# Decoder layer with mixture of experts: the head stacks of both attentions made in halves

## The chip, the cores and the metric

The kernel runs on 1 core of one Trainium2 chip. The metric is the device time of one execution in microseconds (us), the median of several runs.

## The reference

For x of 16 batches x 256 rows x 512, the kernel computes

```
y  = layernorm(x) * w + b
x1 = layernorm(2x + causal_self_attention(y))         16 heads of 32
x2 = layernorm(x1 + cross_attention(q: x1, k and v: context, key mask))
out = layernorm(x2 + experts(x2))                     8 experts, each takes its top 512 rows
```

in float32. In the self attention q, k and v come from y by 512 x 512 matrices; in the cross attention every head of 32 has the same 32 x 32 matrices. Masked energies are set to -1e20 (the kernel adds -1e20). The experts are gelu networks 512 -> 2048 -> 512, weighted with the router's softmax value.

## The kernel before

The first part, `attention_phase`, does attention and both norms batch by batch; the second, `expert_phase`, does the routing and the experts and is not touched.

`attention_phase` writes the work of each engine out by hand. Every engine runs `body(i)` for i from -1 to 17 (`steps`, with a loop over i in the middle), and `body(i)` has two slots of 16 heads each: `slot(i, "self", fill_first)` for the self attention of batch i, then `slot(i, "cross", fill_second)` for the cross attention of batch i - 1. A position p of a slot issues the scores of head p + 2, the transposes of the softmax of head p, on every fourth position the product with v, and then `filler(i, p)`, which spreads the other matrix work over the positions: the k and q of the cross attention (`kx0`, `kx1`, and the transposed x1, `x1t0`, `x1t1`) early in the self slot, y's transposes late in it, the projections `q0`, `q1`, `k0`, `k1` of the next batch in the cross slot, and the output projections. Each such piece goes through one of three PSUM banks by the table `FILLS`, and two engines take it out: ScalarE its high part (`high_part`), VectorE its low part (`low_part`), which frees the bank (`fill_emptied`).

Scores are not taken from the projections as they lie. A float32 product is made of three passes, and the three are made one: for each head, high and low parts of q (and of k) are stacked on the 128 partitions (`qs`, `ks`). That is done by DMAs on SyncE's queue (SP), in `stack`: for q and k each, 4 parts x 4 groups of 32 partitions, so 32 DMAs for a stack of one batch, each of 32 rows of 1024 float32, from SBUF to SBUF:

```
for j, part in enumerate(order):
    for g in range(HG):
        sp.dma_start(
            dst[HD * j:HD * (j + 1), g, :, :].bitcast(F32),
            src[part][HD * g:HD * (g + 1), :, :].bitcast(F32)).then_inc(stacked[kind], 16)
```

The third index of `qs` and `ks` is h // 4, so that two of its four values are eight heads. TensorE waits for `stacked[kind]` ahead of head 0 of a slot (L401). A stack of the cross attention reads `kp` and `xt`, one of the self attention `qp` and `kp`; whoever writes these anew waits for the stack: ScalarE ahead of `kx0` (L843), GpSimd ahead of the split of y into `xt` (`split_y`, L939). GpSimd's body is a fixed list: widening of the reciprocal sums (`widen`) of each group of four heads, the roots of the three norms (`ln_root`), the two halves of `split_y`, `x1res`, and the context's split. SP's body is one too: second mask rows, x for the next batch (`xln`), the cross stack, x for the residual, two stores of x2, the logits, context and mask, the self stack. An instruction that waits there holds back all that stand behind it. The cross mask is added on TensorE by a product of `identb` and `maskb` (L407).

## Time and profile before

| | |
|---|---|
| runs | 2374.14 to 2383.47 us, median 2381.42 |
| the profiled execution: its own time | 2381.87 us |
| the profiled execution: its span | 2380.1 us |
| TensorE, matmuls | 2062.6 us busy (87% of the span) |
| TensorE, weight loads | 1535.1 us (64%) |
| VectorE | 1273.0 us (53%) |
| ScalarE | 1087.5 us (46%) |
| GpSimd | 372.6 us (16%) |
| DMAs of SP's queue | 96648 packets, 272.32 MB, 41.7% of 16 engines |

The profile is of one execution. Busy time is that of the instructions; semaphores, registers and the issuing of DMAs don't count. SPq is SP's queue: a row of it gives how long SP took to issue a DMA or a run of DMAs, not how long the bytes moved. Weight loads run beside the matmuls. A row with [a <-b] tells that the engine sat idle for a just before it, and that b released it. The granted clock is 1.00 at 2.4 GHz and 0.50 at 1.2 GHz.

### The profile page before, as it was taken

To read this page: it belongs to the slowest core of one execution; us is meant where nothing else is said; L and a number is where in the kernel's file an instruction comes from. 1 tells how busy PE (TensorE), PEld (TensorE's weight loads), DVE (VectorE), ACT (ScalarE), POOL (GpSimd) and SP (SyncE) were. 2 spreads that over 40 slices of the span, in tenths; PEclk is the share of its full clock that TensorE was granted. 3 is DMA by queue.
4 is the path that set the end of the run, shared out by engine and by line. 5 is a ranking of instruction groups with operands and counts; after the bars stand their busy time and mean duration, and the time that the engine had idled before them with its cause. 6 is when DMAs were issued, how large, how long until landed. Compare 5 with 4: busy or idle time off the path is not lost. (4 is left out here: it accounts for less than half of the span.)

```text
span 2380.1 us, 41913 instructions
## 1 busy us (share of the span) xinstructions
PE 2062.6 (87%) x13221; PEld 1535.1 (64%) x13311; DVE 1273.0 (53%) x2790; ACT 1087.5 (46%) x3081; POOL 372.6 (16%) x476
## 2 busy tenths in 40 slices
PE   3778898898898898898898897329999999999996
PEld 2556666666666665665665664128887887878885
DVE  1355566566466466565565565464435444444466
ACT  2454554555465465464465464103444434444442
POOL 1111211211211211211211211010101101011033
PEclk9989999999999999999999998659999999999998
DMA  5355546446446446446446443212424333244275
GB/s 155 96 125 135 128 120 140 120 119 147 113 119 151 109 119 152 108 121 151 108 124 147 109 111 91 96 53 72 146 89 128 101 132 93 87 130 143 88 228 183
DMA packets 103945, 290.98 MB, mean 122 GB/s; under 512 B 22088, under 2 KB 28616, under 8 KB 95304
## 3 DMA queue, kind: packets, MB, share of 16 engines
q1 hardware_dynamic: 96648, 272.32, 41.7%
q0 software_dynamic: 7232, 17.83, 2.8%
q8 instruction: 36, 0.59, 0.1%
q14 instruction: 29, 0.24, 0.0%
HBM read 122.16 MB, written 33.69 MB: 65 GB/s over the span
## 5 line engine op out<-in xcount | busy, mean ns | idle before, releaser
L806 ACT ACTIVATE pr<-head,nmax 128x256 f32<-128x256 f32 (+1 forms) x1024 | 452.6, 456 | 205.6 <-DVE nmax L647 170.8
L426 PE MATMUL head<-ident,pr 128*128 128x128 f32 x1792 | 296.0, 284 | 41.4 <-ACT pr L806 41.3
L655 DVE COPY pt<-head 128x512 f32<-128x512 f32 (+1 forms) x320 | 202.2, 632 | 143.8 <-PE outT L442 141.1
L410 PE MATMUL head<-ks_self,qs_self 128*128 128x256 f32 x512 | 173.7, 422 | 121.3 <-DMA ks_self<-kp_lo 108.9
L1537 ACT ACTIVATE h<-h,b1t 128x512 f32<-128x512 f32 x128 | 88.1, 688 | 403.2 <-PE h L1284 400.5
L1424 DVE TENSOR_TENSOR h_lo<-h,h_hi 128x512 fp32r<-128x512 f32 x128 | 88.8, 693 | 331.1 <-ACT h_hi L1541 331.1
L410 PEld LDWEIGHTS head<-ks_self,qs_self 128*128 128x128 f32 x512 | 92.4, 202 | 235.5 <-issue 151.1
L426 PEld LDWEIGHTS head<-ident,pr 128*128 128x128 f32 x1792 | 208.7, 145 | 54.5 <-ACT pr L806 53.1
L643 DVE TENSOR_REDUCE nmax<-head 128x2 f32<-128x512 f32 x256 | 175.2, 684 | 117.5 <-PE head L410 116.8
L806 ACT ACTIVATION_READ_ACCUMULATOR pr<-head,nmax 128x1 f32 x1024 | 216.1, 211 | 0.0
L1254 PE MATMUL y<-w_hi,h_hi 128*128 128x512 f32 x512 | 205.6, 402 | 0.5
L1284 PE MATMUL h<-fxt_hi,w_hi 128*128 128x512 f32 x512 | 201.1, 393 | 1.4 <-DVE fxt_lo L1413 1.4
L1284 PE MATMUL h<-fxt_lo,w_hi 128*128 128x512 f32 x512 | 200.2, 391 | 0.0
L1284 PE MATMUL h<-fxt_hi,w_lo 128*128 128x512 f32 x512 | 200.1, 391 | 0.0
L1254 PE MATMUL y<-w_hi,h_lo 128*128 128x512 f32 x512 | 199.8, 390 | 0.0
L1254 PE MATMUL y<-w_lo,h_hi 128*128 128x512 f32 x512 | 199.5, 390 | 0.0
L935 POOL COPY rspread<-rinv 128x256 f32<-128x256 f32 x128 | 51.2, 400 | 789.0 <-DVE rinv L659 789.0
L821 ACT COPY rsb<-outT 128x256 f32<-128x256 f32 x128 | 47.8, 373 | 267.5 <-PE outT L451 266.9
L646 DVE TENSOR_REDUCE nmax<-head 128x1 f32<-128x128 f32 x256 | 72.8, 285 | 174.7 <-PE head L414 174.5
L410 PE MATMUL head<-ks_cross,qs_cross 128*128 128x256 f32 x512 | 152.9, 381 | 14.5 <-DMA qs_cross<-xt_lo 14.5
L465 PE MATMUL fill<-wo,ot_self 128*128 128x512 f32 x256 | 143.9, 682 | 0.0
L815 ACT COPY pt<-head 128x384 f32<-128x384 f32 (+1 forms) x192 | 99.9, 520 | 79.7 <-PE head L426 77.0
(225 smaller groups left out, 4301.8 us busy)
## 6 DMA issues: line engine op xcount, KB each, us to landing
w1raw<-in_w SPq DMA_DIRECT2D x32, 1024.0 KB, 5.7
w2raw<-in_w SPq DMA_DIRECT2D x32, 1024.0 KB, 4.9
qs_self<-qp_hi SPq DMA_DIRECT2D x128, 128.0 KB, 2.4
qs_self<-qp_lo SPq DMA_DIRECT2D x128, 128.0 KB, 2.4
ks_self<-kp_hi SPq DMA_DIRECT2D x128, 128.0 KB, 2.4
ks_self<-kp_lo SPq DMA_DIRECT2D x128, 128.0 KB, 2.4
ks_cross<-kp_hi SPq DMA_DIRECT2D x128, 128.0 KB, 2.4
ks_cross<-kp_lo SPq DMA_DIRECT2D x128, 128.0 KB, 2.4
```

The source lines that it names most:

```text
L410: last = nc.tensor.matmul(s[:, t * T:(t + 1) * T], qs[kind][:, h % HG, h // HG, t * P:(t + 1) * P], ks[kind][:, h % HG, h // HG, :], start ...
L426: last = nc.tensor.transpose(hb[h % HG][:, col:col + P], pr[h % 2][:, t * T + k * P:t * T + (k + 1) * P], ident[:])
L465: last = nc.tensor.matmul(ps[:, :], ot[kind][:, c, t * P:(t + 1) * P], w[:, c, :], start=c == 0, stop=c == C - 1)
L643: last = nc.vector.tensor_reduce(nmax[:, h, :], s[:, :].rearrange("p (t k) -> p t k", t=TT), AX.X, ALU.max, negate=True)
L646: nc.vector.tensor_reduce(nmax[:, h, 0:1], s[:, 0:P], AX.X, ALU.max, negate=True)
L655: nc.vector.tensor_copy(pt[h % HG][:, 0:w], hb[h % HG][:, 0:w]).then_inc(copied[False], 1)
L806: last = nc.scalar.activation(pr[h % 2][:, t * T:t * T + w], hb[h % HG][:, t * T:t * T + w], ACT.Exp, bias=nmax[:, h, t:t + 1], accum_out= ...
L815: nc.scalar.copy(pt[h % HG][:, 0:w], hb[h % HG][:, 0:w]).then_inc(copied[True], 1)
L1254: last = nc.tensor.matmul(yp[s][:, :], hp[k][a][:, s * P:(s + 1) * P], w2[g % 2][x][:, m, :], start=f == 0 and n == 0, stop=f == FC - 1 an ...
L1284: last = nc.tensor.matmul(hps[k][:, :], w1[g % 2][a][:, c, m * P:(m + 1) * P], xt[x][:, c, :], start=c == 0 and n == 0, stop=c == C - 1 an ...
L1424: nc.vector.tensor_tensor(hp[f % 2][1][:], h[:, :], hp[f % 2][0][:].bitcast(F32), ALU.subtract).then_inc(h_split, 1)
L1537: nc.scalar.activation(h[:, :], hps[f % 2][:, :], ACT.Gelu_apprx_tanh, bias=b1t[:, e, f:f + 1]).then_inc(gelu, 1)
```

## The change

- `stack` becomes `stack_half`: one name (kx0, kx1, x1t0, x1t1 or q0, k0, q1, k1) at a time, as soon as that one's bank is emptied; each DMA has 32 rows of 512 float32, 16 DMAs a name. A stack has two semaphores, one for heads 0 to 7 and one for heads 8 to 15, and TensorE waits for the first ahead of head 0 and for the second ahead of head 8.
- The projections run in the order q0, k0, q1, k1 (before: q0, q1, k0, k1), on TensorE, ScalarE and VectorE alike.
- x for the layer's first norm is loaded behind the cross stack, one batch further ahead; its statistics on VectorE stand at positions 3 and 4 (before: 5 and 6).
- GpSimd takes x2's root ahead of the split of y, and both halves of the split behind the third widening; x2's second statistics are one position earlier. Each half of the split waits for its half of the cross stack.
- ScalarE's waits for the stacks are per half too: kx0 and kx1 for the halves of the self stack, q and k likewise.
- The loop over i ends one iteration earlier, and that iteration is written out.
- The mask of the cross attention is on TensorE in both kernels.

```diff
@@ -49,7 +49,7 @@
 FIRST, LAST = -1, B + 1
-LOOP = (3, B - 1)
+LOOP = (3, B - 2)
 
@@ -76,8 +76,8 @@
     ("logit", "post", 2, "whole"),
-    ("q0", "qkv", 0, "split"), ("q1", "qkv", 1, "split"),
-    ("k0", "qkv", 0, "split"), ("k1", "qkv", 2, "split"),
+    ("q0", "qkv", 0, "split"), ("k0", "qkv", 1, "split"),
+    ("q1", "qkv", 0, "split"), ("k1", "qkv", 2, "split"),
     ("wo0", "wo", 0, "sum"), ("wo1", "wo", 1, "sum"),
@@ -238,7 +238,7 @@
         ld_mask = sem("ld_mask")
-        stacked = {k: sem(f"stacked_{k}") for k in ("self", "cross")}
+        stacked = {k: [sem(f"stacked_{k}{n}") for n in range(2)] for k in ("self", "cross")}
         stored_x2 = sem("stored_x2")
@@ -327,32 +327,33 @@
             sp.wait_ge(wsplit, 4)
-
-            def stack(kind, i, b):
-                q = (qp if kind == "self" else xt, qs[kind], (0, 1, 0, 1))
-                k = (kp, ks[kind], (0, 0, 1, 1))
-                for (src, dst, order), last in ((q, "q1"), (k, "k1")) if kind == "self" else ((k, "kx1"), (q, "x1t1")):
-                    was_emptied(sp, i, last[:-1] + "0")
-                    was_emptied(sp, i, last)
-                    for j, part in enumerate(order):
-                        for g in range(HG):
-                            sp.dma_start(
-                                dst[HD * j:HD * (j + 1), g, :, :].bitcast(F32),
-                                src[part][HD * g:HD * (g + 1), :, :].bitcast(F32)).then_inc(stacked[kind], 16)
+            sp.dma_start(xln[:, :, :], io["x"][0].rearrange("(t p) d -> p t d", p=P)).then_inc(ld_x, 16)
+
+            def stack_half(kind, i, name):
+
+                dst, order = (ks[kind], (0, 0, 1, 1)) if name[0] == "k" else (qs[kind], (0, 1, 0, 1))
+                src = kp if name[0] == "k" else qp if kind == "self" else xt
+                n = int(name[-1])
+                was_emptied(sp, i, name)
+                for j, part in enumerate(order):
+                    for g in range(HG):
+                        sp.dma_start(
+                            dst[HD * j:HD * (j + 1), g, 2 * n:2 * n + 2, :].bitcast(F32),
+                            src[part][HD * g:HD * (g + 1), 2 * n:2 * n + 2, :].bitcast(F32)).then_inc(stacked[kind][n], 16)
 
...
                     sp.dma_start(maskraw[:, :], io["mask"][i - 1, P:T]).then_inc(ld_mask, 16)
-                if have["qkv"]:
-                    src = io["x"][i + 1].rearrange("(t p) d -> p t d", p=P)
-                    if has_use(i - 1, "yt1"):
-                        filled(sp, i - 1, "yt1")
-                    sp.dma_start(xln[:, :, :], src).then_inc(ld_x, 16)
                 if have["prep"]:
                     hold(sp, scored, heads_before(i, "self"))
-                    stack("cross", i, i - 1)
+                    for name in ("kx0", "kx1", "x1t0", "x1t1"):
+                        stack_half("cross", i, name)
+                if has_use(i + 1, "yt1"):
+                    src = io["x"][i + 2].rearrange("(t p) d -> p t d", p=P)
+                    filled(sp, i, "yt1")
+                    sp.dma_start(xln[:, :, :], src).then_inc(ld_x, 16)
                 if have["wo"]:
@@ -379,7 +380,8 @@
                         hold(sp, scored, heads_before(i, "self") + H)
-                    stack("self", i, i + 1)
+                    for name in ("q0", "k0", "q1", "k1"):
+                        stack_half("self", i, name)
 
@@ -394,11 +396,11 @@
                 s = hb[h % HG]
-                if h == 0:
-                    b = i if kind == "self" else i - 1
-                    pe.wait_ge(stacked[kind], (b + 1) * 2 * HG * HG * 16)
-                    if kind == "cross":
-                        pe.wait_ge(mask_done, (b + 1) * TT)
+                b = i if kind == "self" else i - 1
+                if h % (H // 2) == 0:
+                    pe.wait_ge(stacked[kind][h // (H // 2)], (b + 1) * 2 * HG * HG * 16)
+                if h == 0 and kind == "cross":
+                    pe.wait_ge(mask_done, (b + 1) * TT)
                 four_back = (i, kind, h - HG) if h >= HG else at(i, kind, h - HG)
@@ -590,9 +592,9 @@
                     if p in (4, 5, 6):
-                        projection(i, "q1", ((0,), (1, 2), (3,))[p - 4])
+                        projection(i, "k0", ((0,), (1, 2), (3,))[p - 4])
                     if p in (6, 7, 8):
-                        projection(i, "k0", ((0,), (1, 2), (3,))[p - 6])
+                        projection(i, "q1", ((0,), (1, 2), (3,))[p - 6])
                     if p in (9, 10):
@@ -716,10 +718,10 @@
                     low_pair(i, "x1t", p - 5, xt)
-                if p in (5, 6) and have["qkv"]:
-                    if p == 5:
+                if p in (3, 4) and have["qkv"]:
+                    if p == 3:
                         dve.wait_ge(ld_x, 16 * (i + 2))
-                    ln_stats("y", xln, i + 1, p - 5)
+                    ln_stats("y", xln, i + 1, p - 3)
                 if p == 7 and have["qkv"]:
@@ -730,9 +732,9 @@
                     add_x2(i, t)
-                if p in (9, 12) and have["post"]:
-                    was_emptied(dve, i, f"wox{(p - 9) // 3}")
-                    ln_stats("x2", x2, i - 2, (p - 9) // 3)
+                if p in (9, 11) and have["post"]:
+                    was_emptied(dve, i, f"wox{(p - 9) // 2}")
+                    ln_stats("x2", x2, i - 2, (p - 9) // 2)
                 if p == 13 and have["post"]:
@@ -741,10 +743,10 @@
                     nc.vector.tensor_tensor(bdqk[1][:], bdraw[:, 0, :], bdqk[0][:].bitcast(F32), ALU.subtract).then_inc(wsplit, 1)
-                if p in (4, 7) and have["qkv"]:
-                    low_pair(i, "q", (p - 4) // 3, qp)
-                if p in (9, 11) and have["qkv"]:
-                    low_pair(i, "k", (p - 9) // 2, kp)
+                if p in (4, 9) and have["qkv"]:
+                    low_pair(i, "q", p // 9, qp)
+                if p in (7, 11) and have["qkv"]:
+                    low_pair(i, "k", p // 11, kp)
                 if p == 14 and have["wo"]:
@@ -839,8 +841,8 @@
                 if p in (1, 2) and have["prep"]:
-                    if p == 1 and has_use(i - 1, "k1"):
-                        act.wait_ge(stacked["self"], (i + 1 if within(i, 0, B) else B) * 2 * HG * HG * 16)
+                    if has_use(i - 1, "k1"):
+                        act.wait_ge(stacked["self"][p - 1], (i + 1 if within(i, 0, B) else B) * 2 * HG * HG * 16)
                     high_part(i, f"kx{p - 1}", pair(kp[0], p - 1))
@@ -879,14 +881,14 @@
                                          bias=bs[:, 0:1]).then_inc(frees("logit"), 1)
-                if p in (4, 7) and have["qkv"]:
-                    if p == 4 and not have["prep"] and i >= 0:
-                        act.wait_ge(stacked["self"], (i + 1) * 2 * HG * HG * 16)
-                    high_part(i, f"q{(p - 4) // 3}", pair(qp[0], (p - 4) // 3))
-                if p in (9, 11) and have["qkv"]:
-                    if p == 9 and have["prep"]:
-                        act.wait_ge(stacked["cross"], i * 2 * HG * HG * 16)
-                    high_part(i, f"k{(p - 9) // 2}", pair(kp[0], (p - 9) // 2))
+                if p in (4, 9) and have["qkv"]:
+                    if have["self"]:
+                        act.wait_ge(stacked["self"][p // 9], (i + 1) * 2 * HG * HG * 16)
+                    high_part(i, f"q{p // 9}", pair(qp[0], p // 9))
+                if p in (7, 11) and have["qkv"]:
+                    if have["prep"]:
+                        act.wait_ge(stacked["cross"][p // 11], i * 2 * HG * HG * 16)
+                    high_part(i, f"k{p // 11}", pair(kp[0], p // 11))
 
@@ -938,8 +940,8 @@
 
-                if k == 0 and have_prep(i):
-                    hold(pool, stacked["cross"], i * 2 * HG * HG * 16)
+                if have_prep(i):
+                    hold(pool, stacked["cross"][k], i * 2 * HG * HG * 16)
                 was_emptied(pool, i, f"yt{k}")
@@ -961,13 +963,12 @@
                     widen(i, "self", 1)
+                if have["post"]:
+                    ln_root("x2", i - 2)
+                if have["self"]:
+                    widen(i, "self", 2)
                 if have["qkv"]:
                     split_y(i, 0)
-                if have["self"]:
-                    widen(i, "self", 2)
-                if have["post"]:
-                    ln_root("x2", i - 2)
-                if have["qkv"]:
                     split_y(i, 1)
@@ -987,7 +988,8 @@
                     if have["prep"] and not have["qkv"]:
-                        hold(pool, stacked["cross"], i * 2 * HG * HG * 16)
+                        for n in range(2):
+                            hold(pool, stacked["cross"][n], i * 2 * HG * HG * 16)
                     nc.gpsimd.tensor_copy(xt[0][:, :, :], ctxt[:, :, :]).then_inc(ctx_high, 1)
```

SP's queue in the loop body, ahead of and in the cross stack. Before (kp and xt hold k and q of the cross attention, in high and low parts; ISA and REGISTER_ALU rows are register arithmetic and waits):

```order
L347 DMA maskraw<-in_mask 128x256
L161 ISA
L352 ISA [waits fill_full0]
L352 DMA xln<-in_x 128x2x512
L161 ISA
L161 ISA [waits scored]
L161 ISA [waits fill_emptied0]
L339 DMA ks_cross<-kp_hi 32x1024 [waits fill_emptied1]
L339 DMA ks_cross<-kp_hi 32x1024 x7
L339 DMA ks_cross<-kp_lo 32x1024 x8
L161 REGISTER_ALU
L161 REGISTER_ALU [waits fill_emptied0]
```

With the change:

```order
L348 ISA [waits mask_done]
L348 DMA maskraw<-in_mask 128x256
L161 ISA
L161 ISA [waits scored]
L340 DMA ks_cross<-kp_hi 32x512 [waits fill_emptied0]
L340 DMA ks_cross<-kp_hi 32x512 x7
L340 DMA ks_cross<-kp_lo 32x512 x8
L161 ISA
L340 DMA ks_cross<-kp_hi 32x512 [waits fill_emptied1]
L340 DMA ks_cross<-kp_hi 32x512 x7
L340 DMA ks_cross<-kp_lo 32x512 x8
L161 REGISTER_ALU
```

x's load has gone from ahead of the stack, and the first issue waits for one bank in place of two; each row of DMAs has 512 elements where it had 1024, and what were the 16 DMAs of k are now two groups of 16.

GpSimd in the loop body, from y's root to y's split. Before (xtf is y transposed, xt its high and low parts, which the cross stack reads first; vare_x and rstd_x are x2's here):

```order
L161 REGISTER_ALU
L935 COPY rspread<-rinv 128x256 [waits spread,inverted]
L161 ISA
L161 ISA [waits stacked_cross]
L944 CAST xt_hi<-xtf 128x512 [waits fill_emptied0]
L161 ISA
L946 TENSOR_TENSOR xt_lo<-xtf,xt_hi 128x512 [waits y_high]
L161 REGISTER_ALU
L935 COPY rspread<-rinv 128x256 [waits spread,inverted]
L161 REGISTER_ALU
L927 TENSOR_SCALAR vare_x<-mv_x 128x2 [waits aggr_x2]
L929 TENSOR_TENSOR rstd_x<-vare_x,half 128x2 [waits root_x2]
```

With the change:

```order
L161 REGISTER_ALU
L937 COPY rspread<-rinv 128x256 [waits spread,inverted]
L161 REGISTER_ALU
L929 TENSOR_SCALAR vare_x<-mv_x 128x2 [waits aggr_x2]
L931 TENSOR_TENSOR rstd_x<-vare_x,half 128x2 [waits root_x2]
L161 REGISTER_ALU
L937 COPY rspread<-rinv 128x256 [waits spread,inverted]
L161 ISA
L161 ISA [waits stacked_cross0]
L946 CAST xt_hi<-xtf 128x512 [waits fill_emptied0]
L161 ISA
L948 TENSOR_TENSOR xt_lo<-xtf,xt_hi 128x512 [waits y_high]
```

The root of x2 and the third widening now stand ahead of the split, which waits for the first half of the cross stack alone; the split's second half waits for the second.

## Rows read from the trace of the kernel before

**Rows 1.** Waits of the whole span (engine line, releaser: us in total, times, longest)

```profile
PE head L410 <- DMA ks_self<-kp_lo: 108.9, 16, 17.9
...
PE head L426 <- ACT pr L806: 41.3, 51, 2.3
...
POOL xt_hi L944 <- DMA qs_cross<-xt_lo: 136.6, 14, 11.5
```

**Rows 2.** Windows of one iteration and of its two slow places

```profile
core 0: us, PE busy (x) PEld busy (x) DVE busy (x) ACT busy (x) POOL busy (x), PEclk, DMA share, GB/s
567.00:655.80 88.80, 80.29 (x561) 56.79 (x565) 51.75 (x117) 47.11 (x168) 15.40 (x22) 0.94 0.52 127
...
646.70:653.50 6.80, 5.19 (x15) 3.37 (x15) 2.52 (x6) 2.10 (x9) 0.00 (x0) 0.50 0.12 28
...
605.50:611.00 5.50, 5.50 (x42) 4.19 (x42) 2.13 (x5) 3.72 (x14) 2.90 (x3) 0.69 0.15 38
```

**Rows 3.** TensorE ahead of the self heads (start, us, engine line op names)

```profile
641.11 1.88 PE L465 MATMUL fill<-wo,ot_self 128*128 128x512 f32 x4
648.31 0.79 PE L410 MATMUL head<-ks_self,qs_self 128*128 128x256 f32 x2 [5.32 <-DMA ks_self<-kp_lo]
```

**Rows 4.** Three engines between self and cross heads

```profile
597.27 0.62 POOL L944 CAST xt_hi<-xtf 128x512 fp32r<-128x512 f32 x1 [9.38 <-DMA qs_cross<-xt_lo]
...
598.03 1.27 POOL L946 TENSOR_TENSOR xt_lo<-xtf,xt_hi 128x512 fp32r<-128x512 f32 x1
...
600.80 2.22 DVE L675 TENSOR_SCALAR x<-x,mv_x,rstd_x 128x512 f32<-128x512 f32 x2 [2.52 <-POOL rstd_x L929]
...
604.55 0.55 PE L426 MATMUL head<-ident,pr 128*128 128x128 f32 x3 [1.95 <-ACT pr L806]
```

**Rows 5.** SP's queue through one iteration

```profile
574.78 4.98 SPq L339 DMA_DIRECT2D ks_cross<-kp_hi  x8
...
585.16 2.41 SPq L339 DMA_DIRECT2D qs_cross<-xt_hi  x4
...
592.70 2.49 SPq L339 DMA_DIRECT2D qs_cross<-xt_lo  x4
...
618.54 0.36 SPq L378 DMA_DIRECT2D maskraw<-in_mask  x1
```

**Rows 6.** The first two stack issues, and windows at and inside the stack

```profile
574.78 1.16 SPq L339 DMA_DIRECT2D ks_cross<-kp_hi  x2
...
574.78:575.90 1.12, 1.05 (x5) 0.58 (x5) 1.12 (x4) 0.02 (x1) 0.00 (x0) 1.00 0.00 0
...
588.00:592.00 4.00, 4.00 (x40) 2.86 (x29) 3.25 (x10) 2.30 (x9) 0.00 (x0) 1.00 0.89 202
```

**Rows 7.** SP's queue: small loads at the start, a store of x2

```profile
8.77 5.41 SPq L327 DMA_DIRECT2D bdraw<-in_wx  x12
...
609.63 0.40 SPq L367 DMA_DIRECT2D x_rows<-x  x1
```

**Rows 8.** TensorE's first q0 product, VectorE's low part of q0

```profile
610.05 0.36 PE L496 MATMUL fill<-xt_hi,wq_hi 128*128 128x256 f32 x1
...
618.12 0.69 DVE L680 TENSOR_TENSOR qp_lo<-fill,qp_hi 128x512 fp32r<-128x512 f32 x1 [1.52 <-ACT qp_hi L825]
```

**Rows 9.** Start-up and the last two cross slots: VectorE, TensorE, SP

```profile
100.19 0.69 DVE L680 TENSOR_TENSOR qp_lo<-fill,qp_hi 128x512 fp32r<-128x512 f32 x1 [1.27 <-ACT qp_hi L825]
...
1398.30 0.98 PE L410 MATMUL head<-ks_cross,qs_cross 128*128 128x256 f32 x2 [3.35 <-DMA qs_cross<-xt_lo]
...
1436.83 4.96 SPq L339 DMA_DIRECT2D ks_cross<-kp_hi  x8
...
1458.93 0.98 PE L410 MATMUL head<-ks_cross,qs_cross 128*128 128x256 f32 x2 [11.13 <-DMA qs_cross<-xt_lo]
```

## The prediction

> **What bounds the kernel now.** I read the waits of the whole span first, then the SP queue and TensorE in time order around the two places that stood out, then windows for clock and DMA share.
>
> The waits show one large transfer wait on TensorE: 108.9 us until ks_self's last stack has landed, and 41.3 us until ScalarE's pr; GpSimd waits 136.6 us for qs_cross [rows 1]. The span has three stretches: start-up, a regular attention stretch, and the experts, which the change leaves alone. One regular iteration (567.0 to 655.8) lasts 88.8 us; TensorE is busy for 80.29 of it at a mean clock of 0.94, and the DMA engines are busy for 0.52 [rows 2]. So this is a TensorE-paced loop with two holes:
>
> - **Before the self heads.** TensorE finishes wo1's first products at 643.0 and waits 5.32 us for ks_self [rows 3]. From 646.7 to 653.5 the granted clock is 0.50 (the 1.2 GHz level) [rows 2]; TensorE works again from 648.31, so 5.2 us at half rate, 2.6 us lost. Together 7.9 us.
> - **Between self and cross heads.** GpSimd's y split starts at 597.27, when the qs_cross stack has landed; the root of x2 is queued behind it; VectorE waits 2.52 us for that root, and TensorE 1.95 us in the end [rows 4]. The clock is then 0.69 on average over 5.5 us, 1.7 us lost [rows 2]. Together 3.7 us.
>
> If both holes closed and nothing else came, an iteration would last 88.8 - 11.6 = 77.2 us.
>
> **What the stacks cost on SP.** A stack is 32 DMAs of 128 KB. Sixteen issues take 585.16 - 574.78 = 10.38 us, the hold between groups included [rows 5], a pitch of 0.635 us each. The change keeps each transfer's 32 rows, halves the row from 1024 to 512 elements, and doubles the count: 64 DMAs per stack and 128 per iteration, where there were 64. Everything turns on one question: **is the 0.635 us the price of an instruction or of its bytes?**
>
> - For the instruction: in 574.78 to 575.90 two issues have been made (1.16 us for the pair, so the second is almost over) and the DMA engines have moved nothing, share 0.00 [rows 6]. The first pitch is thus paid before a byte moves. In mid-stack (588 to 592) the engines' share is 0.89 and not full [rows 6].
> - For the bytes: 12 DMAs of 4 KB with 32 rows took 5.41 us, 0.451 each, and a single 512 KB store from one SBUF side 0.40 us [rows 7]. Small transfers with one SBUF side are cheaper.
>
> The lower bound for the new pitch is the 0.45 of that row, the upper is 0.635. I take 0.635: the nearest row is the stack DMA itself, with the same two SBUF sides and the same 32 rows, and its pitch is there before data moves; the 512 KB store at 0.40 says that bytes alone do not make an issue long.
>
> The Trainium skill, SBUF — State Buffer (Door 1: The DMA port swizzle), says that partitions 0 to 31 reach 8 of 16 ports, about 218 GB/s. By that rule 128 KB take 0.60 us, the stack is bound by its ports, and a half would take 0.30. The measured rate of 202 GB/s in rows 6 fits it, the two issues ahead of any byte do not; by the rule the first rival below is what happens.
>
> **The sum for one iteration, at 0.635.** SP now works in a ring with the others; s is the issue of kx0's first DMA.
>
> 1. kx0, kx1, x1t0, x1t1: 4 x 10.38, less the last hold (0.3): s+41.2.
> 2. The last one lands and GpSimd starts its cast 2.08 us after the issue's end (595.19 to 597.27) [rows 4, 5]; cast and subtraction last to 599.30, 2.03 us [rows 4]: s+45.3. The second half of y's split must wait for x1t1, since it overwrites what those DMAs read. Queued behind it on GpSimd are the widening of the last self group and x1res; TensorE waits for it at cross head 1, with the q projection.
> 3. From TensorE's first q0 product (610.05) to the end of SP's second mask load (618.90) and 0.3 for a hold, 9.2 us; q0's low part is out by 618.81 [rows 5, 8]: s+54.5. x's load, x2's two stores and the logits lie in this stretch or beside the split and cost nothing more.
> 4. q0, k0, q1, k1: 41.2: s+95.7. Their projections come every 5 to 7 us, SP needs 10.38 each, so none is waited for.
> 5. Loop step, mask load and holds to the next kx0: bounds 0.65 (one issue and one hold) and 2, I take 1.3: s+97.0.
>
> So SP's round takes 97.0 us where TensorE needs 77.2. The difference shows as three new stalls: ScalarE at self head 2 (kp's second half may be overwritten only when k1's stack has landed; the exponentials are queued behind that wait, and TensorE's transposes wait for those), TensorE at the first cross head (x1t0 is the third group on the queue, landed at s+32.6), and TensorE at y's split. Part 3 is TensorE's pace right behind a stall: it costs nothing more or 2.6 us, as at the self stack; I take 1.0. **An iteration lasts 98.0 us instead of 88.8.**
>
> **The whole.** Iteration 0 has the first self stack behind running heads: q0 is out at 100.9 [rows 9], and 41.2 + 1.3 later, at 143.6, the first cross stack starts. Fourteen rounds of 98.0 bring the fifteenth to 1515.6, its first cross head to 1548.2; it was at 1398.3 [rows 9]: +150. The last iteration has no projections to hide its stack: now 32 DMAs lie between kx's start (1436.83) and the first head (1458.93) [rows 9], afterwards 48, 32.6 us, less some 1.8 by which kx0 may start ahead of kx1: +8.7. Sum +158. The experts stay. Against the profiled execution's own 2381.9 us (its span is 2380.1) that is **2540 us**, and the median of the runs, 2381.4, gives the same. Per 10 ns of pitch the sum moves by 128 x 14 + 64 + 96 = 1952 issues, 19.5 us; it is even at a pitch of 0.554.
>
> Edits that cost nothing: the new order of q0, k0, q1, k1 and its banks (each part still has its own two heads of slack); x's load behind the cross stacks (it lands half an iteration ahead of y's statistics, even two heads earlier as they now are). x2's root ahead of the split closes the second hole, but with SP as the bound that is given away to step 2. The mask on TensorE is in both kernels: nothing.
>
> **Rivals.**
>
> - **Bytes set the pitch: faster.** The new pitch is 0.45 or less. Then x1t0 lands 48 x 0.45 + 2 = 23.6 us after s, 9 us earlier than above, split and stacks are never late, SP's round is 74 us and TensorE's 77.2 bounds. 14 x 11.6 = 162 less: 2220 us, to 2276 with part of it lost. For it: 0.451 in rows 7, and the rate of 202 GB/s [rows 6]. Against it: the pitch ahead of the first byte. It decides below 0.50. Chance 0.15.
> - **In between.** The pitch is a part per instruction and a part per byte: halfway, 0.54, SP's round is 86 us, and the whole 2355; from 0.554 down to 0.50 it is faster (2382 to 2276), from 0.554 up to 0.62 slower (2382 to 2510). Chance 0.10 for the faster part, 0.03 for no change, 0.10 for the slower.
> - **As forecast**, a pitch of 0.62 to 0.65, with the price of the clock at either end: 2510 to 2575. Chance 0.62.
>
> A measurement of this kernel can tell 0.5% (12 us) from no change. Faster by more 0.25, within it 0.03, slower 0.72. The range leaves out the whole of the first rival and the lowest piece of the second, 0.18, and 0.02 above: 2320 to 2575. The likeliest case's own range is 2510 to 2575.
>
> **What would show it.** In the new profile: stack DMAs of 64 KB whose groups of 16 still take about 10.4 us on SP, an SP queue with no gap from q0 to the next x1t1, a DMA share of about half of 0.89 within a stack, 98 us per iteration. TensorE's 5.3 us for ks_self gone, waits for qs_cross and for xt_lo of y's split in its place, ScalarE idle ahead of kp_hi; VectorE's wait for x2's root gone. The prediction is wrong if a group of 16 takes under 8.9 us (0.554 each), or if the groups are as long as I say and TensorE still does not wait.

## The result, and the profile after

The change makes the kernel slower: **2540.76 us** (2539.42 to 2550.02, 4 runs) against 2378.62 (2374.14 to 2383.47, 4 runs), a ratio of 1.069 with a 95% interval of 1.0654 to 1.0725. (The median of before that stands further up, 2381.42, is that of three of these four runs.) The profiled execution is the longest of the four: 2550.02 us, its span 2548.3, so it is 168 us longer than that of before.

SP's queue through one round of the changed kernel (start, us, engine line op names, count), to be held against [rows 5]:

```profile
644.33 4.97 SPq L340 DMA_DIRECT2D ks_cross<-kp_hi  x8
...
654.55 4.95 SPq L340 DMA_DIRECT2D ks_cross<-kp_hi  x8
...
664.73 2.41 SPq L340 DMA_DIRECT2D qs_cross<-xt_hi  x4
...
682.42 2.50 SPq L340 DMA_DIRECT2D qs_cross<-xt_lo  x4
...
699.15 2.44 SPq L340 DMA_DIRECT2D qs_self<-qp_hi  x4
...
734.83 5.02 SPq L340 DMA_DIRECT2D ks_self<-kp_lo  x8
740.60 0.34 SPq L348 DMA_DIRECT2D maskraw<-in_mask  x1
```

A run of eight takes 4.97 us, as it did with rows twice as long, though each transfer now carries half the bytes. From kx0 to kx1 it is 654.55 - 644.33 = 10.22 us, before 10.38 for the same sixteen issues. The queue is in a stack from 644.33 to 684.92 and from 699.15 to 739.85, and the next round follows at once.

The window of that round with one inside its stack, and the same 97 us of the kernel before (busy us of each engine with its count, the granted clock, the DMA engines' share, GB/s):

```profile
644.30:741.30 97.00, 81.76 (x558) 58.99 (x564) 50.66 (x116) 47.51 (x167) 15.34 (x22) 0.90 0.45 116
648.40:652.40 4.00, 4.00 (x37) 3.14 (x36) 3.33 (x12) 3.04 (x11) 1.28 (x3) 0.70 0.41 99
```

```profile
644.30:741.30 97.00, 84.54 (x571) 59.83 (x578) 54.27 (x122) 49.20 (x176) 15.41 (x22) 0.92 0.50 123
```

The change gets through one iteration in it, 558 matmul rows, where before 561 took 88.8 us [rows 2]. The DMA engines are less busy than they were, 0.45 in place of 0.50, and inside a stack they move 99 GB/s where they moved 202 [rows 6], while SP issues without a gap. So inside a stack it is the issuer that is at its limit, and not the transfer path. Between the two stacks, from 684.92 to 699.15, SP for the most part waits for the other engines.

Where the waits now are, over the whole span (total us, times, longest); the first, the second and the last answer to [rows 1]:

```profile
POOL xt_hi L946 <- DMA qs_cross<-xt_lo: 230.3, 28, 12.8
...
PE head L428 <- ACT pr L808: 132.2, 38, 10.1
...
ACT kp_hi L827 <- DMA ks_self<-kp_lo: 117.1, 15, 10.9
PE head L412 <- DMA qs_cross<-xt_lo: 93.8, 16, 20.7
...
PE fill L498 <- POOL xt_lo L948: 46.7, 14, 3.9
...
PE head L412 <- DMA ks_self<-kp_lo: 35.1, 3, 15.5
```

TensorE's wait for ks_self has fallen from 108.9 us to 35.1, all of it in the start-up (15.46, 9.33 and 10.26 us, the last at 130.8). In its place stand three waits per iteration. TensorE in time order through the round:

```profile
645.92 0.90 PE L428 MATMUL head<-ident,pr 128*128 128x128 f32 x3 [7.56 <-ACT pr L808]
676.30 0.99 PE L412 MATMUL head<-ks_cross,qs_cross 128*128 128x256 f32 x2 [4.26 <-DMA qs_cross<-xt_lo]
688.72 0.58 PE L498 MATMUL fill<-xt_hi,wq_hi 128*128 128x256 f32 x1 [3.14 <-POOL xt_lo L948]
```

The first names ScalarE, but ScalarE itself was held. Its row just before, and GpSimd's ahead of the third wait:

```profile
644.47 0.59 ACT L827 CAST kp_hi<-fill 128x512 fp32r<-128x512 f32 x1 [7.17 <-DMA ks_self<-kp_lo]
```

```profile
686.57 0.61 POOL L946 CAST xt_hi<-xtf 128x512 fp32r<-128x512 f32 x1 [8.13 <-DMA qs_cross<-xt_lo]
```

All three go back to SP: kp may be overwritten only when the last self group has landed, x1t0 is third on the queue, and y's split follows the last group. Together 7.56 + 4.26 + 3.14 = 14.96 us of stall, where TensorE had 5.32 + 1.95 [rows 3, 4].

### The profile page after: what moved, and what is told of

The parts are those of the page before. It is cut to its first block and busy times, and to the rows that moved or that the text cites. A ratio compares the mean times of both kernels' runs of the same rounds, so it can differ in the third digit from the quotient of the medians.

```text
span 2548.3 us, 42681 instructions
## 1 busy us (share of the span) xinstructions
PE 2102.1 (82%) x13221; PEld 1576.3 (62%) x13311; DVE 1260.2 (49%) x2790; ACT 1093.7 (43%) x3081; POOL 371.4 (15%) x476
## 5 line engine op out<-in xcount | busy, mean ns | idle before, releaser
L428 PE MATMUL head<-ident,pr 128*128 128x128 f32 x1792 | 305.2, 290 | 132.4 <-ACT pr L808 132.2
L428 PEld LDWEIGHTS head<-ident,pr 128*128 128x128 f32 x1792 | 217.0, 149 | 141.8 <-ACT pr L808 140.6
L1426 DVE TENSOR_TENSOR h_lo<-h,h_hi 128x512 fp32r<-128x512 f32 x128 | 88.8, 694 | 331.4 <-ACT h_hi L1543 331.4
L412 PE MATMUL head<-ks_cross,qs_cross 128*128 128x256 f32 x512 | 164.1, 404 | 93.9 <-DMA qs_cross<-xt_lo 93.8
L412 PE MATMUL head<-ks_self,qs_self 128*128 128x256 f32 x512 | 181.1, 437 | 35.7 <-DMA ks_self<-kp_lo 35.1
L510 PE MATMUL fill<-wv,xtf 128*128 128x512 f32 x256 | 157.2, 703 | 0.0
L817 ACT COPY pt<-head 128x384 f32<-128x384 f32 (+1 forms) x192 | 99.6, 519 | 93.1 <-PE head L428 93.0
L682 DVE TENSOR_TENSOR kp_lo<-fill,kp_hi 128x512 fp32r<-128x512 f32 x64 | 44.1, 689 | 180.7 <-ACT kp_hi L827 180.6
```

What stands on the lines that cost most here:

```text
L412: last = nc.tensor.matmul(s[:, t * T:(t + 1) * T], qs[kind][:, h % HG, h // HG, t * P:(t + 1) * P], ks[kind][:, h % HG, h // HG, :], start ...
L428: last = nc.tensor.transpose(hb[h % HG][:, col:col + P], pr[h % 2][:, t * T + k * P:t * T + (k + 1) * P], ident[:])
L510: last = nc.tensor.matmul(ps[:, :], xtf[:, c, t * P:(t + 1) * P], wv[:, c, :], start=c == 0, stop=c == C - 1)
L817: nc.scalar.copy(pt[h % HG][:, 0:w], hb[h % HG][:, 0:w]).then_inc(copied[True], 1)
L1426: nc.vector.tensor_tensor(hp[f % 2][1][:], h[:, :], hp[f % 2][0][:].bitcast(F32), ALU.subtract).then_inc(h_split, 1)
```

## Experiments

Two theories stand against each other. **Issues**: SP pays about 0.635 us per instruction for a copy from SBUF to SBUF, whatever its size, so 128 issues take 81.3 us, and with some 16 us in which SP waits for the others or does other work, the ring is one of 97 us. **Bytes**: the pitch is the transfer's, and the loss comes from another part of the change (the order of the projections, of GpSimd, the waits for halves).

### The disputed price by itself

The kernel before, with bursts of four DMAs of 32 rows ahead of its first stack, each burst waited for; row lengths 1024, 512 and 32 float32:

```diff
+            for w_ in (1024, 512, 32):
+                for r in range(12):
+                    sp.dma_start(row(v["cross"], 32 * (r % 4), 32, w_), rows_in[32 * (r % 4):32 * (r % 4) + 32, 0:w_]).then_inc(probed, 16)
...
+            for n_, w_ in ((32, 1024), (32, 512), (32, 32), (128, 1024)):
+                for r in range(3):
+                    for g in range(4 if n_ == 32 else 1):
+                        sp.dma_start(row(x1res, 32 * g, n_, w_), row(v["cross"], 32 * g, n_, w_)).then_inc(probed, 16)
...
+                    sp.wait_ge(probed, m)
```

> The kernel before with extra DMAs on SP ahead of the first stack, in bursts of four: rows of 1024, 512 and 32 float32 on 32 partitions, first from HBM to SBUF, then the same from SBUF to SBUF, at last three single ones of 128 partitions x 1024 from SBUF to SBUF. Theory (an issue has a price of its own, set by what kind of copy it is): the SBUF-to-SBUF bursts of four take about 2.5 us at all three row lengths (0.63 each), the HBM bursts about 1.8 (0.45 each), both whatever the row. Rival (bytes set the pitch): the SBUF bursts take 2.5 us at 1024, 1.3 to 1.8 at 512, and 1.3 or less at 32, and the HBM bursts shrink with the row too. The single ones of 128 partitions: 0.53 by the theory, up to 2 by the rival.

SP's queue, bursts of four: from HBM with rows of 1024 and of 32, then from SBUF to SBUF with rows of 1024, 512 and 32:

```profile
17.78 1.71 SPq L337 DMA_DIRECT2D v_cross<-in_x  x4
...
45.81 1.70 SPq L337 DMA_DIRECT2D v_cross<-in_x  x4
...
48.73 2.52 SPq L344 DMA_DIRECT2D x1res<-v_cross  x4
...
65.79 2.41 SPq L344 DMA_DIRECT2D x1res<-v_cross  x4
...
80.56 2.41 SPq L344 DMA_DIRECT2D x1res<-v_cross  x4
```

Rows of 4 KB and rows of 128 B cost the same: 2.52 and 2.41 us for four, and the second burst with rows of 4 KB, at 53.05, took 2.41 as well. (Of the nine bursts from SBUF to SBUF one was longer, the first with rows of 2 KB, 2.90 us.) With HBM on one side it is 1.71 and 1.70. So the size does not count over a factor of 32, the kind of copy does. In a burst the first issue is the short one, 0.51 us in the last burst, and the next ones start 0.63 to 0.64 us apart (81.11, 81.75, 82.38), with rows of 128 B: that is the pitch of the stacks. The three single copies of 128 partitions, 512 KB each, kept SP for 0.53, 0.51 and 0.47 us, where 0.53 was expected by the issues and up to 2 by the bytes. This also accounts for the row on which the faster rival stood: the 0.451 of [rows 7] fits the price of a load from HBM, and small copies from SBUF to SBUF aren't cheap.

What stays open: all stack DMAs of all kernels here have 32 rows. A price per row in place of one per instruction would look the same in them; against it stand only the three copies of 128 rows, each issued by itself.

### Half the bytes with the same count

The kernel before; each stack DMA copies half the row. **Half of the stacking is left out**, and heads 8 to 15 use the operands of heads 0 to 7, so the arithmetic has the same amount:

```diff
-                                dst[HD * j:HD * (j + 1), g, :, :].bitcast(F32),
-                                src[part][HD * g:HD * (g + 1), :, :].bitcast(F32)).then_inc(stacked[kind], 16)
+                                dst[HD * j:HD * (j + 1), g, 0:2, :].bitcast(F32),
+                                src[part][HD * g:HD * (g + 1), 0:2, :].bitcast(F32)).then_inc(stacked[kind], 16)
...
-  qs[kind][:, h % HG, h // HG, t * P:(t + 1) * P], ks[kind][:, h % HG, h // HG, :],
+  qs[kind][:, h % HG, h // HG % 2, t * P:(t + 1) * P], ks[kind][:, h % HG, h // HG % 2, :],
```

> The kernel before with the same 32 DMAs per stack, but each moves only the first half of its row (heads 0 to 7), and the scores of heads 8 to 15 are computed from the stacks of heads 0 to 7, so that half of the stacking is left out. Theory (price per issue): groups of 16 still take 10.3 us on SP, TensorE still waits 5.3 us for ks_self, and the time stays within 1% of before, 2379 us. Rival (bytes set the pitch): groups of 16 take 5 to 7.5 us, the wait is gone, 7.9 us less in 14 iterations, 2270 us.

Measured: 2339.64 us (2332.99 to 2341.96), ratio 0.9828 (0.9812 to 0.9844). SP's queue, the wait, and two windows:

```profile
566.43 4.96 SPq L339 DMA_DIRECT2D ks_cross<-kp_hi  x8
...
576.77 2.40 SPq L339 DMA_DIRECT2D qs_cross<-xt_hi  x4
```

```profile
PE head L410 <- DMA ks_self<-kp_lo: 100.2, 16, 17.5
```

```profile
637.48:723.01 85.53, 77.88 (x564) 55.57 (x564) 51.71 (x116) 47.02 (x167) 15.39 (x22) 0.98 0.30 83
637.40:640.80 3.40, 3.23 (x12) 2.62 (x13) 1.93 (x5) 1.74 (x8) 0.00 (x0) 0.51 0.00 0
```

The pitch did not move: sixteen issues in 10.34 us with half the bytes, in the stack itself, beside all the other work. The expectation for the time was missed, though: within 1% was expected, and it is 1.7% faster. The wait for ks_self shrank by only 8.7 us in all, by my reading because a smaller transfer lands 0.4 us sooner (2.0 us after its issue in place of 2.4). Per iteration the gain is 3.3 us (85.5 against 88.8), and most of it is clock: the low level is granted for one stretch of 3.40 us, where the kernel before has it for 6.8 us after the self wait and part of 5.5 us after the cross one [rows 2]. Why the clock is so much better was not settled: the earlier landing, the halved traffic and the operands that heads 8 to 15 share with heads 0 to 7 all came with this edit.

### The root of x2 ahead of y's split

The kernel before with this part of the change alone: x2's root and the third widening stand ahead of y's split on GpSimd, and VectorE takes x2's second statistics at position 11 in place of 12 (a line that the extract below leaves out). The stacks are whole, as they were:

```diff
+                if have["post"]:
+                    ln_root("x2", i - 2)
+                if have["self"]:
+                    widen(i, "self", 2)
                 if have["qkv"]:
                     split_y(i, 0)
-                if have["self"]:
-                    widen(i, "self", 2)
-                if have["post"]:
-                    ln_root("x2", i - 2)
-                if have["qkv"]:
                     split_y(i, 1)
```

> The kernel before with one part of the change alone: x2's root and the third widening ahead of y's split on GpSimd, x2's second statistics one position earlier. Theory (SP has room here, so the second hole of 3.7 us counts): 14 x 3.7 = 52 us less, 2327 us, VectorE's wait of 2.52 us for rstd_x and TensorE's 1.95 us gone. Rival (the gap is filled by the next wait, since the first self-to-cross transposes depend on other late work): no change, 2379 us.

Measured: 2331.72 us (2326.94 to 2334.49), ratio 0.9788 (0.9773 to 0.9804). The waits and one iteration:

```profile
PE head L410 <- DMA ks_self<-kp_lo: 107.7, 16, 17.8
...
PE head L426 <- ACT pr L806: 16.3, 40, 1.5
```

```profile
629.70:715.00 85.30, 78.76 (x564) 55.88 (x564) 51.80 (x116) 46.98 (x167) 15.57 (x22) 0.96 0.53 132
```

This part of the change is good: the second hole closes, 3.5 us per iteration against the 3.7 that the prediction counted for it (2332 us, where 2327 was expected), and the wait for ks_self stays.

### Whole copies and half copies, stack by stack

Three kernels from the changed one, with its orders and banks. `stack_whole` waits for both banks and issues full rows:

```diff
+            def stack_whole(kind, i, name):
+                was_emptied(sp, i, name + "0")
+                was_emptied(sp, i, name + "1")
+                for j, part in enumerate(order):
+                    for g in range(HG):
+                        sp.dma_start(
+                            dst[HD * j:HD * (j + 1), g, :, :].bitcast(F32),
+                            src[part][HD * g:HD * (g + 1), :, :].bitcast(F32)).then_inc(stacked[kind][0], 16)
```

Both stacks whole, 64 issues per iteration:

> The changed kernel with the stacks whole again (32 DMAs of 1024-element rows, each stack behind both of its banks), all other edits kept: order q0, k0, q1, k1, x behind the cross stack, root ahead of the split. Theory (the count of issues costs the time): q's stack must wait for q1, now at position 9, so it starts some 5.7 us later and TensorE waits about 11 us for ks_self where it waited 5.3; the root gives 3.7 back; 2400 us, with 2380 to 2420. Rival (the new order and the moved x load cost the time): 2500 us or more.

The cross stack whole, the self stack in halves, 96 issues:

> The changed kernel with halves for the self stack alone: the cross stack is whole again (32 DMAs), so 96 issues per iteration where the change has 128 and the kernel before 64. Theory (SP's issues in a ring with the others): the ring now runs over ScalarE's wait at self head 2 for k1's landing: from there 42 us to q0's first issue, 41.2 us of issues, 1.8 us of landing, 85 us per iteration, 1 more for the low clock; against 88.8 of before 14 x 2.8 to 3.8 less, 2325 to 2340 us. Rival (halves are slow as such, by contention or short rows, in proportion to their number): half of the change's loss, 2460 us.

The self stack whole, the cross stack in halves, 96 issues:

> The changed kernel with halves for the cross stack alone (64 issues), the self stack whole (32): again 96 per iteration. Theory (place on the queue decides): y's split waits for x1t1, the last of 64 issues, about 10 us later than TensorE could use it, and the self stack follows it and is waited for as before or longer (about 11 us, since q1 comes late): 95 to 101 us per iteration, 2465 to 2550 us. Rival (the count alone decides): as with halves for the self stack alone, 96 issues either way.

| stacks (cross, self) | issues | median us | ratio (95%) |
|---|---|---|---|
| whole, whole | 64 | 2402.38 | 1.0078 (1.0058 to 1.0098) |
| whole, halves | 96 | 2350.57 | 0.9869 (0.9853 to 0.9886) |
| halves, whole | 96 | 2586.48 | 1.0854 (1.0836 to 1.0872) |
| halves, halves (the change) | 128 | 2540.76 | 1.069 (1.0654 to 1.0725) |

The first of them settles the part of the order of projections: with the count back at 64 everything else of the change together costs 0.8%, not 7% (x2's root, worth 2.1% by itself, included). 2402 us is also what was expected. What costs is a longer self wait; waits of the whole span, both stacks whole:

```profile
PE head L424 <- DMA ks_self<-kp_lo: 189.6, 16, 20.7
```

It is about 11 us per iteration, by my reading since q's issues can start only when q1 is out, and q1 now comes after k0.

The last two of the three say that the count alone does not tell the time: with 96 issues each, one is faster than before, the other slower than the change itself. The waits of halves for cross and whole for self:

```profile
PE head L424 <- DMA ks_self<-kp_lo: 189.8, 16, 20.7
...
PE head L424 <- DMA qs_cross<-xt_lo: 84.6, 16, 20.5
...
PE fill L510 <- POOL xt_lo L960: 62.9, 14, 5.5
```

Both kinds of wait are paid in full, the self one of a whole stack and the cross ones of a doubled stack, and an iteration takes 101.8 us on average. I had expected 2465 to 2550 us, so this one was missed; I had not added them up as they stand. The self stack in halves and the cross stack whole has neither; what it has is one wait of the change (waits of the whole span):

```profile
PE head L440 <- ACT pr L820: 132.0, 40, 9.7
```

That is ScalarE at self head 2: kp's second half may be overwritten only when k1, last on the queue, has landed. SP now has slack, 21.3 us between its cross stack and its self stack. The iteration is the expected one (85.3 us against 85 and 1 for the clock), but the time is not: 2350.57 us lies above the 2325 to 2340 expected. The start-up is missing in that sum: the first cross stack starts at 151.65, 14.0 us later than in the kernel before (137.68), much as in the change (151.05).

### k's second half ahead of q's

The starting point is the kernel with the cross stack whole and the self stack in halves. SP issues k1 ahead of q1, and k gets semaphores of its own, which ScalarE waits for ahead of kx0 and kx1:

```diff
-                    for name in ("q0", "k0", "q1", "k1"):
+                    for name in ("q0", "k0", "k1", "q1"):
...
-                        act.wait_ge(stacked["self"][p - 1], (i + 1 if within(i, 0, B) else B) * 2 * HG * HG * 16)
+                        act.wait_ge(stacked_k[p - 1], (i + 1 if within(i, 0, B) else B) * HG * HG * 16)
```

> As the run with halves for the self stack alone, but SP issues q0, k0, k1, q1, and q and k have semaphores of their own, so that ScalarE's wait for kp ends with k1, 10.3 us earlier. Theory (the ring over ScalarE's wait binds): that ring falls to 75 us, and the one over the cross stack (whole, 20.6, landing, 16 us to q0's issue, 41.2, 1.3) takes over with 81 to 82 us: 14 x 7 less than before, 2275 to 2290 us, faster than both kernels. Rival (SP's total of issues alone counts, not where the queue is waited for): the same as with q0, k0, q1, k1.

Measured: 2292.8 us, ratio 0.9626 (0.961 to 0.9642), 81.2 us per iteration on average. The iteration is as expected (81 to 82), the time 3 us above the 2275 to 2290 expected; here too the first cross stack starts late, at 148.40. The stall at self head 2 is gone; a smaller one is left, on VectorE ahead of the mask, which SP loads behind q1:

```profile
638.40 0.30 DVE L721 TENSOR_SCALAR maskb<-maskraw 128x256 bf16<-128x256 int32 x1 [3.42 <-DMA maskraw<-in_mask]
```

The same edit in the changed kernel, with its 128 issues:

> The changed kernel with one edit: SP issues q0, k0, k1, q1, and k's stacks have semaphores of their own, so that ScalarE's wait at self head 2 ends with k1, 10.3 us earlier. The same edit took 58 us off where the cross stack was whole. Theory (in the changed kernel SP's round of 128 issues binds, and it is the same in any order): 97 to 98 us per iteration as before the edit, 2530 to 2550 us; the stall at self head 2 goes and comes back in full at the cross heads and at y's split. Rival (each of the three stalls costs by itself): 14 times the 7.7 us of self head 2 less, 2430 us.

Measured: 2544.62 us, ratio 1.0693 (1.0669 to 1.0717), so nothing gained. Its waits over the whole span, and TensorE's two in one round:

```profile
PE head L414 <- DMA qs_cross<-xt_lo: 157.3, 16, 20.7
PE head L417 <- DVE pt L662: 60.8, 31, 6.3
PE fill L503 <- POOL xt_lo L953: 46.5, 14, 3.7
```

```profile
640.63 0.50 PE L417 MATMUL head<-ks_self,qs_self 128*128 128x256 f32 x2 [2.72 <-DVE pt L662]
...
668.94 0.60 PE L414 MATMUL head<-maskb,identb 128*128 128x512 bf16 x1 [8.48 <-DMA qs_cross<-xt_lo]
```

The stall at self head 2 has gone and come back at two other places: about 4 us of it at the first cross head (8.48 where it was 4.26; 93.8 us in all before and 157.3 now), and 2.72 us at the self heads, where VectorE waits for the mask that SP loads behind q1. At y's split, where the expectation also put a part of it, nothing came (46.7 and 46.5). The three stalls of a round are 8.48, 2.72 and 3.64 us, 14.84 together, where the change had 14.96, and a round is 97.8 us. This is the test of the ring: where SP bounds, a stall cured elsewhere moves to the next places that wait for SP.

### Fewer issues

From the kernel of 2292.8 us: k whole between the two halves of q, and the projections in the order q0, k0, k1, q1 on TensorE, ScalarE and VectorE. 32 issues for the cross stack, 48 for the self one:

```diff
-    ("q1", "qkv", 0, "split"), ("k1", "qkv", 2, "split"),
+    ("k1", "qkv", 0, "split"), ("q1", "qkv", 2, "split"),
...
-                    for name in ("q0", "k0", "k1", "q1"):
-                        stack_half("self", i, name)
+                    stack_half("self", i, "q0")
+                    stack_whole("self", i, "k")
+                    stack_half("self", i, "q1")
```

> As the run with q0, k0, k1, q1, with k's self stack whole again (16 issues of 1024-element rows behind k1) and q's in two halves around it; the projections too run in the order q0, k0, k1, q1 on all engines. 80 issues per iteration: self 48, cross 32. Theory (the ring of SP's issues binds until it is shorter than TensorE's own 77.2 us): the self stack needs 31 us where it needed 41, q1's half still lands ahead of self head 8, and the round over the cross stack falls to 71 us: TensorE's pace is left, 77 to 79 us per iteration, 2220 to 2250 us. Rival (what is left in the loop is not SP): as with q0, k0, k1, q1 in halves, 2293 us.

Measured: **2220.44 us** (2217.81 to 2221.86), ratio 0.9325 (0.9308 to 0.9342), faster than both kernels. One iteration, and its SP queue at the end of the self stack:

```profile
600.00:677.50 77.50, 75.91 (x567) 54.47 (x566) 51.65 (x117) 47.07 (x167) 15.57 (x22) 1.00 0.58 146
```

```profile
645.92 4.96 SPq L353 DMA_DIRECT2D ks_self<-kp_hi  x8
...
663.64 2.50 SPq L341 DMA_DIRECT2D qs_self<-qp_lo  x4
666.90 0.34 SPq L361 DMA_DIRECT2D maskraw<-in_mask  x1
670.62 4.99 SPq L353 DMA_DIRECT2D ks_cross<-kp_hi  x8
```

The clock is 1.00 throughout, TensorE is busy for 75.91 of 77.50 us, and SP now waits for the others (3.4 us between the mask and the next stack). The stacks move the same bytes per iteration as before. Against the kernel of 2292.8 us two things differ, 16 issues fewer and k1 projected ahead of q1. There SP issued its self stack without a gap for 40.6 us, so it did not wait for a projection; here the stretch is 32.5 us. That points to the issues, but no run has the order of the projections alone. Against the kernel before, the root of x2 is in it too, worth 50 us by itself.

## Why the prediction held

The forecast was 2540 us; the median is 2541, the profiled execution, against which the sum was made, 2550. So the sum is 10 us short in the execution that can be taken apart, and the closeness of the median is partly luck: the profiled execution of before was above its median by 3 us, that of the change by 9.

- **The pitch, 0.635.** Held: sixteen issues take 10.22 us at half the bytes in the changed kernel and 10.34 in the kernel before with half rows, where they took 10.38 whole, and by itself the pitch is the same down to rows of 128 B. The rivals of bytes and of the middle are refuted. The Trainium skill, SBUF — State Buffer (Door 1: The DMA port swizzle), gives about 218 GB/s for partitions 0 to 31; an estimate from that is 0.30 us for a half. Here it took 0.63. Since copies of 4 KB have the same pitch as those of 128 KB, that the latter come out near the page's rate looks like a coincidence of sizes.
- **The ring.** Counted from s = 644.33: the four groups are issued at s+40.6 (predicted 41.2); y's split lets TensorE go at s+44.4 (45.3); q0's first issue stands at s+54.8 (54.5); k1's last ends at s+95.5 (95.7); the next round starts at s+96.9 (97.0). The forecast had 1.0 us more for the clock, 98.0. The nine rounds from 449.0 to 1328.2 last 97.7 on average: each stack takes 40.6 or 40.7 us, a little less than the 41.2 of the sum, and the stretch between the stacks 14.2 to 15.8, more than its 13.3. Over all fourteen, from s at 151.0 to s at 1525.0, it is 98.1 each, because of the second, the third and the last (99.4, 102.5 and 99.6 us), in which SP's issues take longer (42.2 and 43.3 us for the stacks of the third). So 98.1 against 98.0 is closer than the terms are.
- **The three stalls** came where they were put, 7.56, 4.26 and 3.14 us, and x2's root no longer holds VectorE. In the kernel before that edit is worth 50 us by itself; that it gains nothing where SP bounds follows from the ring, and was not run by itself.
- **The term that was mis-sized is the start-up.** "q0 is out at 100.9" was taken over from the kernel before, though the change halves the first stack too. The changed one has it at 109.1. The first self slot had waited once, 17.92 us ahead of head 0; now it waits twice. TensorE's rows in the changed kernel, heads 0 and 8 of batch 0:

```profile
63.74 0.79 PE L412 MATMUL head<-ks_self,qs_self 128*128 128x256 f32 x2 [15.46 <-DMA ks_self<-kp_lo]
84.47 0.80 PE L412 MATMUL head<-ks_self,qs_self 128*128 128x256 f32 x2 [9.33 <-DMA ks_self<-kp_lo]
```

  That is 24.8 us in place of 17.9. The second half of the first stack has nothing to hide behind either; I had priced the last stack for this, and not the first. The first cross stack then starts at 151.0, 7.4 us after the 143.6 of the forecast (whose terms, 100.9, 41.2 and 1.3, make 143.4), and fourteen rounds that are 0.1 longer each add up to the rest of the 9.4 us by which the fifteenth is late.
- **The last stack.** 32.0 us from kx's start (1594.75) to the first head, predicted 32.6; the growth is 69.33 - 60.63 = 8.7 us, as predicted. TensorE's last two first cross heads, which answer to [rows 9]:

```profile
1557.42 0.99 PE L412 MATMUL head<-ks_cross,qs_cross 128*128 128x256 f32 x2 [7.16 <-DMA qs_cross<-xt_lo]
...
1626.75 0.99 PE L412 MATMUL head<-ks_cross,qs_cross 128*128 128x256 f32 x2 [20.74 <-DMA qs_cross<-xt_lo]
```

  159.1 us by the first (150 predicted), 8.7 more by the second, 0.4 behind it: the 168 us of the span. (The forecast's own 149.9 and 8.7 make 158.6, which it gave as 158.)

## What to carry to other kernels

Before cutting a transfer into pieces, count the issues of the queue per iteration, multiply by the pitch that the trace shows for just this kind of copy, and add the time in which the queue waits for others; if the sum passes the iteration (here 81.3 and some 16 against 88.8 us), the pieces must be earned back by fewer ones elsewhere. The same goes for the start-up, where nothing hides the first stack. Cut only the transfer that is waited for at its first half, and put ahead on the queue what another engine wants to overwrite: here 64 issues gave 2379 us, 128 gave 2541, and 80 in an order that fits their users gave 2220, of which x2's root, moved as well, accounts for up to 50. Where a queue bounds a ring, a stall that is cured comes back at the next places that wait for that queue.

## What the hardware showed that I had not expected

- The price of an issue on SP goes by the kind of copy and not by its size: in bursts of four 0.43 us each from HBM to SBUF (1.71 us for four), 0.60 to 0.63 from SBUF to SBUF (2.41 to 2.52), with rows of 128 B as with 4 KB. A single copy of 512 KB over 128 partitions kept SP for 0.47 to 0.53 us.
- The Trainium skill, DMA: Bandwidth & Descriptors (Issuing engines are not separate DMA queues), takes the time to initiate a DMA for usually small against the DMA itself. For copies of 64 KB from SBUF to SBUF this trace disagrees: eight issues keep SP for 4.97 us, 0.62 each, against 2.0 us from an issue to its landing, and since the landings overlap it is the issues that set the pace.
- With half the bytes, the same count and the same pitch, and landings 0.4 us sooner, an iteration was 3.3 us shorter: it had one low-clock stretch of 3.40 us, where there had been one of 6.8 and a second one. The size of this effect is measured; what in that edit brings it is not known.
